# Transformer block with MXFP4 branch on one core: output product in two fp16 parts, maximum built on another engine, weight steps and row operands earlier

### Which function is being tuned?

```python
# x: [4, 2048, 256] float32; 16 heads of 16; all weights [256, 256]
xn = layernorm(x)
q, k, v = xn @ w_q.T, xn @ w_k.T, xn @ w_v.T        # split into 16 heads
weights = softmax(q @ k.T * 16 ** -0.5)             # per batch and head, 2048 x 2048
attn = (weights @ v) @ w_o.T                        # heads put side by side first
x_q = mxfp4_pseudo_quant(xn, delta_act)             # blocks of 32, power-of-two scales
w_q4 = mxfp4_pseudo_quant(ffn_weight, delta_w)
out = x + attn + x_q @ w_q4.T + bias
```

### Which lines change?

The output product of a token tile, for heads 16 to 63, was two fp32 matmuls (one for each half of the contraction) at two places of the head, each with a bank of the ring, a copy by ACT and an addition on POOL. It becomes one group of six fp16 matmuls after tile 13, with one bank, one copy and one addition: POOL splits the normalised attention tile into two fp16 parts (two more operations), and the output weight is split once in the first stage, with a power-of-two scale from its largest magnitude, which is taken on DVE and passed between partitions through DRAM. The negative maximum of a head is no longer reduced on DVE: POOL builds it from the two half maxima in three more small operations. In the first stage the transposes of chunk 1 move behind all of chunk 0, the FFN weight's steps move from chunks 1 to 4 into chunks 1 to 3, the key operand's rows of ones are set later in the chunk on DVE, and a head's row operands are loaded ahead of its score operands, all at the chunk's first store and with a semaphore of their own. The reciprocal of the tile scales is built from exponent bits.

The core of the diff:

```diff
--- before.py
+++ after.py
@@ -40,17 +40,19 @@
 KR = NPR * HD
 KS = KR + 2
 MAX_ROW = 64
+INVERSE_BITS = float(254 << 23)
 SHIFT_UNIT = 2.0 ** 15
 X_UNIT, W_EXP = 2.0 ** 11, 4
 QK_UNIT = X_UNIT * 2.0 ** W_EXP
 V_EXP = 14
-V_UNIT = X_UNIT * 2.0 ** V_EXP
+A_EXP = 6
+V_UNIT = X_UNIT * 2.0 ** (V_EXP - A_EXP)
 WD = 3 * D
 FILL_CHUNK, FILL_UNITS = CPB + 1, 4
 FILLED = FILL_UNITS * (NCH - FILL_CHUNK)
 SLOTS = 4
 LEAD = 7
-LOAD = 16 * 4 * NPR
...
@@ -58,7 +60,7 @@
 BANKS = 3
 PROBS = 3
 INVERSE_T = 4
-TILE_TURN, QUANT, SHIFT_TURN, FIRST, SECOND = (2, 1), (4, 1), (11, 1), (12, 1), (15, 1)
+TILE_TURN, QUANT, SHIFT_TURN, OUT = (2, 1), (4, 1), (11, 1), (13, 1)
 
 
 def ring_plan():
...
@@ -344,19 +354,34 @@
                              (bias_b[:], bias.rearrange("(a n) -> a n", a=1).to_broadcast([P, D]))):
                 sp.dma_start(dst, src).then_inc(s_w, 16)
 
-            def load_part(g, s, quarter):
+            def spread_amax():
+
+                sp.wait_ge(s_oa, 1)
+                sp.dma_start(o_amax_dram.rearrange("(p a) -> p a", a=1), o_amax[:]).then_inc(s_oas, 16)
+                sp.wait_ge(s_oas, 16)
+                sp.dma_start(o_amaxes[:], o_amax_dram.rearrange("(a n) -> a n", a=1).to_broadcast([P, P])
+                             ).then_inc(s_oal, 16)
+
+            def load_operand(g, s, which, top, loaded):
 
                 b, h = g // H, g % H
-                op, which, parts = ((qop, 0, Q_PARTS), (kop, 1, K_PARTS))[quarter // 2]
-                top = (0, MAX_ROW)[quarter % 2]
+                op, parts = ((qop, Q_PARTS), (kop, K_PARTS))[which]
                 for r, part in enumerate(parts):
                     sp.dma_start(op[top + r * HD:top + (r + 1) * HD, s, :],
                                  parts_dram[b:b + 1, which, part, h * HD:(h + 1) * HD, :]
-                                 .rearrange("b p t -> (b p) t")).then_inc(s_ld[s], 16)
+                                 .rearrange("b p t -> (b p) t")).then_inc(loaded, 16)
+
+            def load_row_operands(g, s):
+                for which in range(2):
+                    load_operand(g, s, which, MAX_ROW, s_lm[s])
+
+            def load_score_operands(g, s):
+                for which in range(2):
+                    load_operand(g, s, which, 0, s_ld[s])
 
             def load_head(g, s):
-                for quarter in range(4):
-                    load_part(g, s, quarter)
+                load_row_operands(g, s)
+                load_score_operands(g, s)
 
             def store_part(n, j):
                 b, c, half = n // CPB, n % CPB, (j % 2) * P
@@ -384,7 +409,12 @@
                             for part in range(4):
                                 sp.wait_ge(s_pst[part], 16 * CPB)
                             sp.wait_ge(s_ones, SLOTS)
-                        load_part(early, early, j)
+                        if j == 0:
+                            load_row_operands(early, early)
+                        if j == 2:
+                            load_score_operands(early, early)
+                    if n == 2 and j == 2:
+                        spread_amax()
                     if n == NCH - 1 and j == 1:
                         sp.dma_start(f_x[:, 0], xf_dram[FIRST_TILE * P:(FIRST_TILE + 1) * P, :]
                                      ).then_inc(s_fx[0], 16)
...
@@ -502,12 +533,20 @@
 
             def split_shift(g):
 
-                pool.wait_ge(s_nm, g + 1)
-                pool.wait_ge(s_sht, g)
-                pool.tensor_scalar(shift_unit[:], negmax[:], 1.0 / SHIFT_UNIT, 0.0, ALU.mult, ALU.add).then_inc(s_sp, 1)
-                pool.wait_ge(s_sp, 3 * g + 1)
+                both = maxes[:, g % 2]
+                pool.wait_ge(s_mx, 2 * KB * (g + 1))
+                if g:
+                    pool.wait_ge(s_sht, g)
+                pool.tensor_tensor(row_rise[:], both[:, :, 1], both[:, :, 0], ALU.subtract).then_inc(s_sp, 1)
+                pool.wait_ge(s_sp, 6 * g + 1)
+                pool.tensor_scalar(row_rise[:], row_rise[:], 0.0, 0.0, ALU.max, ALU.add).then_inc(s_sp, 1)
+                pool.wait_ge(s_sp, 6 * g + 2)
+                pool.tensor_tensor(row_max[:], both[:, :, 0], row_rise[:], ALU.add).then_inc(s_sp, 1)
+                pool.wait_ge(s_sp, 6 * g + 3)
+                pool.tensor_scalar(shift_unit[:], row_max[:], -1.0 / SHIFT_UNIT, 0.0, ALU.mult, ALU.add).then_inc(s_sp, 1)
+                pool.wait_ge(s_sp, 6 * g + 4)
                 pool.tensor_copy(shift_parts[:, 0], shift_unit[:]).then_inc(s_sp, 1)
-                pool.wait_ge(s_sp, 3 * g + 2)
+                pool.wait_ge(s_sp, 6 * g + 5)
                 pool.tensor_tensor(shift_parts[:, 1], shift_unit[:], shift_parts[:, 0], ALU.subtract).then_inc(s_sp, 1)
 
             def quantise(g):
...
@@ -559,8 +598,13 @@
                     split_shift(g + 1)
                 if f >= 0:
                     pool.wait_ge(s_al, 3 * 16 * (f + 1))
-                    pool.wait_ge(s_xm, f)
+                    if f:
+                        pool.wait_ge(s_xo, f)
                     pool.tensor_tensor(a_tile[:], a_raw[:], a_inv[:], ALU.mult).then_inc(s_an, 1)
+                    pool.wait_ge(s_an, 3 * f + 1)
+                    pool.tensor_copy(a_split[:, 0], a_tile[:]).then_inc(s_an, 1)
+                    pool.wait_ge(s_an, 3 * f + 2)
+                    pool.tensor_tensor(a_split[:, 1], a_tile[:], a_split[:, 0], ALU.subtract).then_inc(s_an, 1)
                 if g == NG - H + H // KK + 1:
                     pool.wait_ge(s_te, 2 * 16 * (H // KK))
                     pool.tensor_tensor(a_tail[:, 0], a_tail[:, 0], inv_tail[:, 0], ALU.mult).then_inc(s_ta, 1)
@@ -573,12 +617,10 @@
                 if g < NG - 1:
                     quantise(g + 1)
                 if f >= 0:
-                    pool.wait_ge(s_x0e, f + 1)
-                    pool.tensor_tensor(f_sum[:], f_sum[:], f_first[:], ALU.add).then_inc(s_fs, 1)
-                    pool.wait_ge(s_fs, f + 1)
-                    pool.wait_ge(s_tst, 16 * f)
-                    pool.wait_ge(s_x1e, f + 1)
-                    pool.tensor_tensor(o_tile[:], f_sum[:], f_second[:], ALU.add).then_inc(s_xe, 1)
+                    if f:
+                        pool.wait_ge(s_tst, 16 * f)
+                    pool.wait_ge(s_xoe, f + 1)
+                    pool.tensor_tensor(o_tile[:], f_sum[:], f_first[:], ALU.add).then_inc(s_xe, 1)
                 if last and u == SLOTS - 1:
                     pool.wait_ge(s_xe, f + 1)
                     pool.wait_ge(s_te, 2 * 16 * (H - 1))
...
@@ -666,9 +708,9 @@
                 high(n, 0)
                 if n:
                     low(n - 1, 3)
-                if n + 1 < NCH:
+                if n and n + 1 < NCH:
                     high_x(n + 1, 0)
-                else:
+                elif n:
                     copy_shift(0)
                 high(n, 1)
                 low(n, 0)
@@ -677,13 +719,19 @@
                 if n + 2 < NCH:
                     deviation(n + 2)
                 low(n, 1)
-                if n + 1 < NCH:
+                if n and n + 1 < NCH:
                     high_x(n + 1, 1)
                 high(n, 3)
                 low(n, 2)
                 copy_v(n, 1)
                 if n == 0:
+                    for k in range(KK):
+                        high_x(1, k)
                     factors()
+                if n == FILL_CHUNK - 2:
+                    act.wait_ge(s_oa, 5)
+                    act.activation(wo_split[:, 0].rearrange("p k n -> p (k n)"), wo[:].rearrange("p k n -> p (k n)"),
+                                   ACT.Copy, scale=o_scale[:, 0:1]).then_inc(s_ow, 1)
             low(NCH - 1, 3)
 
             def copy_values(g):
...
@@ -714,14 +762,12 @@
                             act.activation(f_quant[:], sum_bank(g, "quant"), ACT.Copy).then_inc(s_qe, 1)
                         if (t, j) == SHIFT_TURN and g < NG - 1:
                             copy_shift(g + 1)
-                        if (t, j) == FIRST and g >= H:
-                            act.wait_ge(s_x0, g - H + 1)
-                            act.wait_ge(s_fs, g - H)
-                            act.activation(f_first[:], sum_bank(g, "first"), ACT.Copy).then_inc(s_x0e, 1)
-                        if (t, j) == SECOND and g >= H:
-                            act.wait_ge(s_xm, g - H + 1)
-                            act.wait_ge(s_xe, g - H)
-                            act.activation(f_second[:], sum_bank(g, "second"), ACT.Copy).then_inc(s_x1e, 1)
+                        if (t, j) == OUT and g >= H:
+                            act.wait_ge(s_xo, g - H + 1)
+                            if g > H:
+                                act.wait_ge(s_xe, g - H)
+                            act.activation(f_first[:], sum_bank(g, "out"), ACT.Copy, scale=o_scale[:, 1:2]
+                                           ).then_inc(s_xoe, 1)
 
             for g in range(NG):
                 head(g)
...
@@ -835,9 +881,9 @@
                     take_off(n - 1, 3)
```

(154 more changed lines are left out.)

21 lines of the change are left out of this document (12 added, 9 removed).

### Where does the old version spend its time?

The page is one execution under the profiler, slowest core; times in us unless marked ns, Lnnn a source line. Parts: engine busy times, 40 slices in busy tenths (PEclk is TensorE's granted clock), DMA queues, the critical chain, the costliest instruction groups (busy, mean ns, idle before and its releaser), DMA issues.

```text
span 2700.7 us, 64475 instructions
## 1 busy us (share of the span) xinstructions
PE 2634.3 (98%) x26384; PEld 744.4 (28%) x26384; DVE 2468.7 (91%) x2453; ACT 2431.2 (90%) x4669; POOL 862.3 (32%) x1380
## 2 busy tenths in 40 slices
PE   7898999999999999999999999999999999999998
PEld 4452222222222222222222222222222222222223
DVE  6678999999999999999999999999999999999971
ACT  5457999999999999999999999999999999999995
POOL 2113322333223332333233323332333233324341
PEclk9998999999999999999999999999999999999999
DMA  4440111101111111111111111111111111111111
GB/s 144 148 130 31 32 34 32 33 21 32 34 31 38 33 42 45 42 31 42 45 42 31 42 45 42 31 42 45 42 32 41 49 49 40 49 49 49 40 24 48
DMA packets 126942, 124.91 MB, mean 46 GB/s; under 512 B 42588, under 2 KB 109532, under 8 KB 126168
## 3 DMA queue, kind: packets, MB, share of 16 engines
q1 hardware_dynamic: 126648, 120.80, 16.1%
HBM read 85.59 MB, written 34.46 MB: 44 GB/s over the span
## 4 chain that ended last, share of the span: by engine, by line
PE 93%; ACT 4%; DVE 1%; POOL 1%; issue 0%; DMA 0%; SPq 0%; POOLq 0%; DVEq 0%
PE ps_o L876 41%; PE ps_s L911 37%; PE ps_m L801 4%; PE ps_s L766 3%; ACT probs L703 3%; PE ps_s L901 2%; PE ps_s L894 2%; PE ps_m L784 1%; ACT o_raw L693 1%; PE ps_s L886 1%; PE ps_s L773 0%; PE ps_m L967 0%; PE ps_s L815 0%; PE ps_m L741 0%; PE ps_o L741 0%
## 5 line engine op out<-in xcount | busy, mean ns | idle before, releaser
L1111 DVE TENSOR_REDUCE maxes<-ps_m 128x1 f32<-128x1024 f32 x2048 | 2353.8, 1215 | 131.5 <-PE ps_m L801 130.5
L703 ACT ACTIVATE probs<-ps_s 128x512 f32<-128x512 f32 x4096 | 2215.9, 595 | 125.1 <-PE ps_s L911 94.1
L876 PE MATMUL ps_o<-probs,vall 128*17 128x256 f32 x16384 | 1272.2, 385 | 0.0
L911 PE MATMUL ps_s<-qop,kop 50*128 50x512 f16 x4096 | 1247.3, 382 | 19.3 <-ACT probs L703 16.6
L801 PE MATMUL ps_m<-kop,qop 48*128 48x512 f16 x4096 | 1253.5, 382 | 11.1 <-DVE maxes L1111 6.3
L911 PEld LDWEIGHTS ps_s<-qop,kop 50*128 50x128 f16 x4096 | 258.7, 93 | 911.7 <-ACT probs L703 767.9
L876 PEld LDWEIGHTS ps_o<-probs,vall 128*17 128x17 f32 x16384 | 280.2, 95 | 759.5 <-issue 383.5
L801 PEld LDWEIGHTS ps_m<-kop,qop 48*128 48x128 f16 x4096 | 241.4, 94 | 51.4 <-DVE maxes L1111 29.5
L507 POOL TENSOR_SCALAR shift_unit<-negmax 128x16 f32<-128x16 f32 x64 | 13.1, 205 | 664.7 <-DVE negmax L1122 664.7
L557 POOL TENSOR_TENSOR f_sum<-f_sum,f_quant 128x256 f32<-128x256 f32 x48 | 34.8, 725 | 519.8 <-ACT f_quant L714 519.8
L766 PE MATMUL ps_s<-a_tail,w_split 128*128 128x512 f16 x384 | 97.3, 391 | 4.7 <-DVE w_parts L1041 2.4
(11 more groups left out here) (133 smaller groups left out, 1170.9 us busy)
## 6 DMA issues: line engine op xcount, KB each, us to landing
qop<-parts SPq DMA_DIRECT2D x384, 64.0 KB, 2.2
kop<-parts SPq DMA_DIRECT2D x384, 64.0 KB, 2.2
parts<-split SPq DMA_DIRECT2D x64, 256.0 KB, 2.1
probs<-x SPq DMA_DIRECT2D x16, 512.0 KB, 4.1
f_x<-x SPq DMA_DIRECT2D x64, 128.0 KB, 2.2
attn<-o_raw SPq DMA_DIRECT2D x252, 32.0 KB, 1.7
a_raw<-attn SPq DMA_DIRECT2D x48, 128.0 KB
a_inv<-inverses SPq DMA_DIRECT2D x96, 64.0 KB
```

The costliest lines, as they stand in the source:

```text
L703: act.activation(probs[:, (KB * g + t) % PROBS, j], score_bank(g, t, j), ACT.Exp, scale=SCALE).then_inc(s_pr, 1)
L876: mm = pe.matmul(ps_o[32 * j:32 * j + VE, cols], value_rows(g, t), probs[:, (KB * g + t) % PROBS, j, cols], start=(t == 0 and half == 0), ...
L911: pe.matmul(score_bank(g, t, j), kop[0:KS, u, t * P:(t + 1) * P], qop[0:KS, u, j * QC:(j + 1) * QC], start=True, stop=True).then_inc(s_sc, 1)
L1111: dve.tensor_reduce(maxes[:, par, tile, p:p + 1], ps_m[:, bank], AX.XY, ALU.max).then_inc(s_mx, 1)
```

### What were the times without the change?

| what | before |
|---|---|
| median of 3 runs | 2703.87 us (2703.18 to 2704.14) |
| the profiled execution's own time | 2702.58 us |
| its span | 2700.7 us |
| first score block of the main loop starts | 221.2 us |
| PE busy | 2634.3 us, 98% |
| DVE busy | 2468.7 us, 91% |
| ACT busy | 2431.2 us, 90% |
| POOL busy | 862.3 us, 32% |
| DVE busy from 1300 to 1680 us (heads above 15) | 362.99 of 380 us |
| PE wait at the FFN weight's parts before chunk 5 | 2.4 us |
| chain that ended last | PE 93%, ACT 4%, DVE 1%, POOL 1% |

### Faster or slower?

The kernel now needs 1.7% less time.

| | before | after |
|---|---|---|
| median | 2703.52 us (4 runs, 2701.8 to 2704.14) | 2656.23 us (4 runs, 2655.31 to 2657.58) |
| span of the profiled execution | 2700.7 us | 2653.3 us |
| first score block of the main loop | 221.2 us | 211.5 us |
| DVE busy, 1300 to 1680 us | 362.99 us | 368.52 us |
| POOL busy, whole span | 862.3 us | 923.1 us |

The ratio is 0.9826, 95% interval 0.9809 to 0.9843: 47 us (1.7%) faster, where 37 us were forecast. By the spans, 9.7 us of 47.4 us were gained before the main loop starts.

What follows compares the result with a forecast made beforehand. PE was taken to pace the main loop from head 16 on, ACT close behind, and DVE heads 0 to 15. Output product 24, negative maximum 2 and first stage 12 sum to 38 us: 2667 us predicted, between 2655 and 2684 us.

Steps and rivals of the forecast that it cites:

- The output product: Main loop, heads with an output product: one group of 0.76 us replaces two halves of 0.63 us, 24 us over 48 heads.
- The negative maximum: Main loop: taking its 186 ns a head off DVE gains only in the 16 heads bound by DVE, some 2 us.
- 17 us of idle time in 380 us: Heads from 16 on: DVE's idle time, about 17 us, exceeds the 5 us that the output product's saving asks for.
- The first stage: Before the main loop: 4 us from projecting chunk 0 first, some 8 us from earlier loads, weight steps and clock.
- a wait of PE of 10.9 us for chunk 1: First stage: projecting chunk 0 first fills PE's wait for normalised chunk 1; counted as 4 us, an estimate.
- The 4.6 us wait for the row operands: First stage: loading row operands first removes it; with the 2.4 us wait and a lower-clock stretch, some 8 us.
- the 2.4 us wait for the weight's parts: First stage: earlier weight steps remove it; with the 4.6 us wait and a lower-clock stretch, some 8 us.
- POOL's longer chain: Main loop: with three small steps and two splits more, POOL, working a third of the time, should end before tiles 11 and 13.
- The strongest way to a slower kernel: Main loop: POOL ends after tile 11 or 13, PE and ACT stop about 1 us in each of 48 heads: 2715 us.

### Why the forecast held, and where its steps missed

The change made the kernel faster by 47 us, from 2703.5 to 2656.2 us. The forecast was 2667 us, 37 us faster, in a range of 2655 to 2684 us, so the direction and the range held, near the range's lower end, and the gain was put 10 us too low. (The forecast's terms, 24 + 2 + 12, add up to 38 us.) The main cause of the gain is the output product in one fp16 group in place of two fp32 halves, the next the negative maximum taken off DVE. With the two fp32 halves put back the kernel took 2678.4 us (22 us), with the negative maximum put back on DVE 2669.1 us (13 us), with the old reciprocal put back 2659.0 us (3 us). That is 38 of 47 us. By the traces the main loop of 64 heads gained 38 us, 0.50 us in each of the 48 late heads (those with an output product) and 0.22 us in every head, and the stage before it 9.7 us: 4.4 us from the reciprocal, and 5.2 us from the new order, which no run undid.

**The output product: right.** The step was that two halves at 0.63 us each become one group at 0.76 us, as long as another product of the same form in the kernel before, 24 us over 48 heads. The group took 0.76 us from its start to the next step's start, and with the halves back a late head was 0.50 us longer, 38.31 against 37.81 us; the kernel lost 22 us. The page "FP8 and Floating Point Precision" of the Trainium skill, section "TensorE Precision Notes", gives an fp32 matmul four passes through the array. By that rule the halves stream 2 x 4 x 256 = 2048 columns and the group 6 x 256 = 1536, an estimate of 0.21 us less at the 2.4 GHz level that the granted clock of 1.00 stands for here. The trace shows 0.50 us. No run tells what the rest is: one interruption of PE's steps in place of two, and weight loads of 188 ns each for the halves against 98 ns for the group, could both be in it.

**The negative maximum: the step that failed.** The forecast priced it at its busy time, 0.19 us, and let only the 16 early heads gain, in which DVE is busy nearly all the time: some 2 us (16 x 0.19 us would be 3 us). Of the late heads it said that PE sets the pace there, and that DVE has 17 us of idle time in 380 us. With the operation back on DVE, every head was 0.22 us longer, early (37.49 against 37.27 us) and late (38.03 against 37.81 us) alike, and the kernel 13 us. Two things were wrong in it:

- Idle time over a head says nothing about a stretch of it. DVE's idle time stands behind PE's small products. From there on it takes one maximum every 1.13 us while a free step of PE (two score blocks, one row-score unit, one product with the values) takes 1.09 us, so it falls behind by 0.04 us a step, and around tile 8 PE's steps are 1.13 us apart as well. The step right behind the negative maximum took 1.31 us before the change and 1.09 us after it. A spare DVE operation of 0.17 us showed the difference of place: after tile 8 it cost a late head 0.09 us, after tile 14, behind a product of PE, 0.03 us, and an early head 0.09 us at either place. The kernels took 2661.4 and 2659.9 us, too close to be told apart by time alone.
- Busy time is not what an operation takes from its engine. The negative maximum reads the result of the operation right before it and waits for that. It started 0.03 us after the end of its predecessor, where an operation that waits for nothing recent started 0.08 us before it. Start to start that is 0.22 us against 0.09 us.

**The first stage: near in sum by luck, wrong in parts.** The forecast was 12 us, and the main loop started 9.7 us earlier. But only 5.2 us of that came from the steps that the forecast named; the other 4.5 us came at the reciprocal, of which it did not speak. It put 4 us on filling a wait of PE of 10.9 us for chunk 1. That wait was misread: 10.9 us is the first transpose of all, of chunk 0, which the change leaves as it was (after has it too), and the wait for chunk 1 was the other 3.25 us. Chunk 1's projection still began 2.6 us earlier (28.48 against 31.06 us), since the other parts of chunk 0 now run meanwhile, though PE then waits 1.7 us for DVE's low part. PE in the timeline of before and then of after:

```profile
10.95 1.09 PE L741 MATMUL ps_m<-identf,a_tail 128*128 128x128 f32 x4 [10.95 <-POOL a_tail L489]
...
21.60 1.12 PE L741 MATMUL ps_m<-identf,a_tail 128*128 128x128 f32 x4 [3.25 <-POOL a_tail L489]
...
31.06 1.46 PE L766 MATMUL ps_s<-a_tail,w_split 128*128 128x512 f16 x6
...
79.29 1.03 PE L801 MATMUL ps_m<-kop,qop 48*128 48x512 f16 x2 [4.59 <-DMA kop<-parts]
...
86.41 0.60 PE L801 MATMUL ps_m<-kop,qop 48*128 48x512 f16 x2
```

```profile
28.48 1.47 PE L812 MATMUL ps_s<-a_tail,w_split 128*128 128x512 f16 x6 [1.70 <-DVE a_tail L1123]
...
77.23 0.60 PE L847 MATMUL ps_m<-kop,qop 48*128 48x512 f16 x2
...
81.18 0.60 PE L847 MATMUL ps_m<-kop,qop 48*128 48x512 f16 x2
```

The 4.6 us wait for the row operands and the 2.4 us wait for the weight's parts went, as forecast, but new waits of 3.9 us more for DVE's low parts (4.5 against 0.6 us) and 3.2 us for ACT came up in chunks 1 to 4, and the fill began only 2.1 us earlier (77.23 against 79.29 us). By the fill's second unit the lead was 5.2 us (81.18 against 86.41 us), as before the change PE's matmuls behind the 4.6 us wait had run at the lower clock: six of them took 2.76 us, against 1.46 us elsewhere.

**The reciprocal: not seen.** The forecast did not speak of it. On 128x512 elements it took DVE 3.35 us just ahead of a maximum that PE needed; PE waited 4.1 us and then ran at the lower of its two clock levels for a few microseconds (six matmuls in 2.74 us, against 1.46 us elsewhere). With it put back the main loop began 3.2 us later, although the fill had begun 1.2 us earlier, and the kernel took 2.8 us more. It had been in the diff, and PE's 4.1 us wait for DVE among the waits before.

**POOL's longer chain: right.** The strongest way to a slower kernel was that POOL would end too late. It did not. POOL's chain for the negative maximum starts when DVE's last maximum is there and then runs through: in one late head it ended at 1706.04 us and PE took its result at 1708.19 us, and the split of the attention tile ended at 1707.94 us, ahead of the output product at 1712.79 us. Between 1000 and 2400 us PE's waits name ACT alone, 7.6 us in all, and never POOL.

### What carries over to other kernels?

A share of busy time is an average over stretches with different limits: before calling an engine free, lay its pitch beside the pitch of the engine that it feeds in the very stretch where the work is added or taken away. Price a small operation from start to start of its neighbours and not by its busy time, above all if it waits for the operation right before it. And read each wait by its time in the timeline before a gain is hung on it, since nearly all of a total of two waits can belong to the other one.

### What did the runs show of the hardware?

On DVE, maxima of 128x1024 elements from PSUM that wait for nothing recent last 1.21 us each but follow each other every 1.13 us. A 128x16 reduction between them costs 0.09 us if it reads other data, and 0.22 us if it waits for the maximum before it. A DVE reciprocal of 128x512 elements took 3.35 us, where a scale or a mask of the same tile took 0.43 us.
